# A two-layer transformer kernel: second layer's first-half scores by key pieces, the first piece placed by ScalarE, and the start-up zeros shared out

## The chip, the cores and the metric

The kernel runs on all 8 cores of one Trainium2 chip. Each core computes one of the 8 sequences of the batch, with the same program and no exchange between cores. The metric is the device time in microseconds of the slowest core. TensorE, VectorE, ScalarE and GpSimd are called PE, DVE, ACT and POOL in the profile's rows, and SP is the engine that only issues DMAs here.

## The reference, cut to what matters

Per sequence, x is 512 tokens by 128 features, float32, 16 heads of 8 features, 8 experts:

```
xn = layernorm(x)
s  = Wo0 . attention0(xn)      # q, k turned by position (rope), causal mask
g  = silu(xn + expert0[argmax of gate](xn))
x  = x + s * g
xn = layernorm(x)
s  = Wo1 . attention1(xn) + bo # biases on q, k, v; linear bias slope * (key - query); no mask
g  = silu(sum over the top 2 of 8 experts of share * W2.relu(W1.xn))
x  = x + s * g
```

The second layer has no mask, so every query needs all 512 keys for its softmax.

## The kernel before, in words

Tokens are handled in two halves of 256 (t = 0, 1), heads in 4 groups (g) of 4 members (m). Each head owns 32 partitions of a 128-partition operand: 24 rows hold q or k split into a coarse and a fine part (three products of 8 rows), rows 24 to 27 are fixed rows (-1, -1, and the key position twice), which carry the row maximum and the slope. `k_heads` (line 603) holds, for each head, the keys of the head on its own 32 partitions and zeros elsewhere, so that a product over 128 partitions gives the scores of one head.

The steps around the change, by their names in the program:

- `zero`: fills `k_heads` with zeros, 8 ACT copies of 128x1024 (line 951). `ones`: fills `v_ext`, layer 0 by POOL (line 1239), layer 1 by ACT (line 954).
- `fixed`: SP puts the fixed rows into `k_heads` with 4 DMAs (line 685) once all zeros are in; every score step comes after it.
- `ln`, `xn`, `xnT`: layer norm on DVE and POOL, PE transposes, ACT copies the result out (line 900). `proj`: q and k projections (line 741). `hi`/`lo`: the coarse and fine parts. `sel`: PE spreads them to head rows (lines 770 and 771); ACT or DVE copies the result to `q_rows`, and ACT copies keys either to `k_rows` (line 937), from which `kz` moves them to `k_heads` by 4 DMAs (line 698), or straight into `k_heads` by 4 copies of 24 rows (line 945, the "placed at once" groups).
- `s`: scores with queries on the partitions, only to find the row maximum (PE line 787; DVE lines 1171 and 1174). `mx`: POOL splits the maximum in two parts. `mT`: PE turns it and DVE adds it to the queries. `st`: the scores again with keys on the partitions (line 803), ACT takes the exponential (line 974), in layer 0 POOL masks the diagonal blocks (line 1263). `pv`: PE multiplies by the values (line 821). `oc`, `oT`, `onT`, `wo`, `res`: the way back to tokens.
- `gate`, `gate2`, `ohT`, `bc`, `xe`, `y0`: the gate's result is stored to DRAM, read back spread over 128 partitions (SP, line 709), multiplied by the tokens on POOL (line 1271), and used by PE (line 863). In layer 1 `h` and `y1` are the two expert products (lines 877 and 886), with ACT's relu between them (line 1001). `near`: four experts of layer 1 get their spread rows by PE and DVE instead (lines 869 and 1187).
- `warm`: PE products whose result is not used (line 734), put in where the plan leaves PE idle for more than `WARM_GAP`.

The order on each engine is not written by hand. `work()` (line 145) gives each step a duration, what it needs and a rank; `list_schedule()` (line 376) runs an event simulation of the engines with those numbers before the program is built, and always starts the step that could start soonest (within `SLACK`), of these the one of lowest rank. The order that comes out is fixed; on the chip each engine goes through its list in that order and waits at each step for its semaphores. `LOADED` and `ACT_FROM` are the times at which loads have landed and ACT is free in this simulation. `MOST` limits how many of the 7 PSUM banks each kind of step holds.

## Time and profile before

| | us |
|---|---|
| median of 3 runs (lowest, highest) | 175.98 (174.75, 176.6) |
| the profiled execution, its own time | 174.83 |
| its span, slowest core (all cores: 169.4 to 172.9) | 172.9 |
| PE busy in the span | 161.7 |
| DVE busy | 115.9 |
| ACT busy | 107.4 |
| POOL busy | 42.7 |

The span runs from the first to the last instruction of the slowest core, and 174.83 is the time of that same execution. PE's busy time includes its unused products, and it is a busy time of pipelined matmuls with modelled ends, so that it does not show by itself how dense PE is. The granted TensorE clock over the whole span was 0.98 on that core, and no die was behind the other (170.9 and 171.1 us in the median of their cores).

### The profile page before, as it was taken

Reading aid. Unit: us, or ns where it says so; the run is one execution under the profiler, and the core shown is the slowest. Engines: PE = TensorE matmul, PEld = TensorE weight load, DVE = VectorE, ACT = ScalarE, POOL = GpSimd, SP = SyncE. Lnnn points to the kernel's source line nnn. Section 1 sums busy time; section 2 is a strip of 40 time slices with the busy share of each in tenths; the row PEclk is TensorE's granted clock in tenths of the full one; section 3 lists DMA queues with packets and bytes.
Section 4 is the critical chain, followed back from the end, with each engine's and each line's share of the span. In section 5 each row is a group of like instructions: output and inputs, shape, how many; then the busy total and the mean of one; then the engine's idle time right before and its main releaser. Section 6 shows DMA issues by size and latency. Waiting matters only on the chain.

```text
span 172.9 us, 4012 instructions; the slowest of 8 cores (169.4 to 172.9 us)
## 1 busy us (share of the span) xinstructions
PE 161.7 (94%) x1245; PEld 123.2 (71%) x1245; DVE 115.9 (67%) x359; ACT 107.4 (62%) x240; POOL 42.7 (25%) x83
## 2 busy tenths in 40 slices
PE   7739999988999999999999999999999999999992
PEld 3438677755667687776985887788968977887741
DVE  6417769883678999385538888699937874962041
ACT  4996786430417676786547439598457935893740
POOL 5300001649780332320141003910000000400020
PEclk9996999996999999999999999999999999999999
DMA  5960212999910000001330326000000000001000
GB/s 154 217 224 10 25 40 44 158 206 317 285 74 6 0 4 0 0 4 22 71 123 4 70 33 210 6 0 0 4 0 6 0 0 4 0 0 33 1 0 30
DMA packets 6202, 10.30 MB, mean 60 GB/s; under 512 B 748, under 2 KB 4188, under 8 KB 5928
## 3 DMA queue, kind: packets, MB, share of 16 engines
q1 hardware_dynamic: 6032, 9.93, 22.9%
...
q10 hardware_dynamic: 152, 0.14, 0.2%
...
## 4 chain that ended last, share of the span: by engine, by line
PE 81%; DVE 7%; ACT 6%; DMA 2%; issue 2%; POOL 1%; ACTq 0%; DVEq 0%
PE bank L803 15%; PE bank L787 14%; PE bank L821 14%; PE bank L877 8%; PE bank L886 8%; PE bank L863 5%; PE bank L741 4%; ACT k_heads L951 3%; PE bank L830 2%; DVE bank L1171 2%; PE bank L795 2%; PE bank L751 2%; PE warm_ps L734 2%; DMA x_mid<-in_fixed 2%; PE bank L847 1%
## 5 line engine op out<-in xcount | busy, mean ns | idle before, releaser
L974 ACT ACTIVATE probs<-bank 128x512 f32<-128x512 f32 (+1 forms) x112 | 55.9, 573 | 15.9 <-PE bank L803 12.2
L787 PE MATMUL bank<-k_heads,q_rows 128*128 128x512 f32 (+3 forms) x128 | 50.9, 437 | 0.0
L1174 DVE TENSOR_REDUCE row_max<-bank 128x1 f32<-128x512 f32 x64 | 42.1, 687 | 10.8 <-PE bank L787 10.4
L803 PE MATMUL bank<-q_maxed,k_heads 128*128 128x256 f32 x224 | 39.6, 287 | 0.0
L803 PEld LDWEIGHTS bank<-q_maxed,k_heads 128*128 128x128 f32 x224 | 35.5, 190 | 5.2 <-issue 1.5
L1171 DVE CUSTOM_DVE_ANT_0 bank<-bank,in_second_s 128x256 f32<-128x256 f32 (+1 forms) x64 | 29.9, 516 | 5.4 <-PE bank L787 5.3
L787 PEld LDWEIGHTS bank<-k_heads,q_rows 128*128 128x128 f32 x128 | 22.7, 192 | 5.4 <-issue 3.4
L821 PE MATMUL bank<-probs,v_ext 128*32 128x256 f32 (+1 forms) x448 | 25.6, 367 | 0.0
L1001 ACT ACTIVATE hid<-bank 128x256 f32<-128x256 f32 x32 | 12.4, 388 | 17.3 <-PE bank L877 16.7
L1254 POOL CAST max_part<-row_max 128x8 fp32r<-128x8 f32 x16 | 3.2, 198 | 78.4 <-DVE row_max L1174 46.5
L1271 POOL TENSOR_TENSOR spread<-xnT,spread 128x256 f32<-128x256 f32 (+1 forms) x20 | 18.5, 947 | 10.2 <-DMA spread<-expert_rows 7.7
L821 PEld LDWEIGHTS bank<-probs,v_ext 128*32 128x32 f32 x448 | 13.6, 109 | 9.3 <-issue 1.9
L886 PE MATMUL bank<-hid,in_w_s 128*128 128x256 f32 x64 | 18.8, 385 | 0.0
L877 PE MATMUL bank<-spread,in_w_s 128*128 128x256 f32 x64 | 18.1, 380 | 0.0
L734 PE MATMUL warm_ps<-warm_in 128*128 128x384 bf16 x61 | 15.4, 375 | 1.2 <-DVE warm_in L1018 1.2
L983 ACT COPY o_sb<-bank 128x256 f32<-128x256 f32 x16 | 6.0, 378 | 16.9 <-PE bank L821 16.9
L1263 POOL TENSOR_SCALAR_AFFINE_SELECT probs<-probs 128x512 f32<-128x512 f32 x16 | 10.0, 647 | 9.1 <-ACT probs L974 9.1
L877 PEld LDWEIGHTS bank<-spread,in_w_s 128*128 128x128 f32 x64 | 11.1, 190 | 1.1
L886 PEld LDWEIGHTS bank<-hid,in_w_s 128*128 128x128 f32 x64 | 10.6, 189 | 1.4 <-ACT hid L1001 0.5
L863 PE MATMUL bank<-spread,in_expert_s 128*128 128x512 f32 x16 | 9.4, 675 | 1.6 <-POOL spread L1271 1.6
L734 PEld LDWEIGHTS warm_ps<-warm_in 128*128 128x128 bf16 x61 | 6.1, 110 | 5.8 <-issue 2.6
L1179 DVE TENSOR_TENSOR q_maxed<-bank,q_rows 128x256 fp32r<-128x256 f32 x16 | 6.7, 418 | 5.2 <-PE bank L795 5.1
...
## 6 DMA issues: line engine op xcount, KB each, us to landing
...
in_rope_s<-in_rope SPq DMA_DIRECT2D x1, 512.0 KB, 7.5
in_expert_s<-in_expert SPq DMA_DIRECT2D x1, 512.0 KB, 10.5
...
```

The lines of the kernel that those rows point to most:

```text
L734: pe.matmul(warm_ps[:, 0:WARM_COLUMNS], warm_in[:, 0:P], warm_in[:, 0:WARM_COLUMNS], start=True, stop=True)
L787: mm = pe.matmul(bank[:, c:c + n], q_rows[:, g, P * qb:P * qb + P], k_heads[:, g, m, 0:n], start=True, stop=True)
L803: mm = pe.matmul(bank[:, c:c + queries(t, q0)], k_heads[:, g, m, P * kb:P * kb + P], q_maxed[:, g, q0:HCOLS * (t + 1)], start=True, stop=True)
L821: mm = pe.matmul(bank[ROWS * m:ROWS * m + ROWS, HCOLS - n:HCOLS], v_ext[l][:, kb, MEMBERS * g + m, :], probs_of(l, g, t)[:, i, m, c:c + n] ...
L863: pe.matmul(bank[:], col["expert0"][:, D * e:D * e + D], spread[e][:], start=e == 0, stop=e == E - 1)\
L877: pe.matmul(bank[:, 0:HCOLS], col["w1"][:, c], spread[e][:, cols_of(t)], start=True, stop=True).then_inc(full, 1)
L886: pe.matmul(bank[:, 0:HCOLS], col["w2"][:, c], hid_of(t, e, f)[:], start=first, stop=last).then_inc(y1_step.sem, 1)
L974: nc.scalar.activation(probs_of(l, g, t)[:, i, m, 0:n], W.bank(step)[:, 0:n], ACT.Exp, scale=1.0 / SQRT_DK)\
L1001: nc.scalar.activation(hid_of(t, e, f)[:], W.bank(step)[:, 0:HCOLS], ACT.Relu).then_inc(W.free_sem(step), 1)
L1171: ins = dve.tensor_tensor_reduce(out=scores, in0=scores, in1=col["causal"][:, SEQ - n:SEQ], scale=1.0, scalar=LOWEST, op0=ALU.add, op1=ALU ...
L1174: ins = dve.tensor_reduce(most, scores, AX.X, ALU.max)
L1271: nc.gpsimd.tensor_tensor(spread[e][:, c], xnT[l][:, c], spread[e][:, c], ALU.mult).then_inc(xe_done.sem, 1)
```

## The change

- Layer 1, first half of the queries: the scores for the row maximum are computed for two query blocks and one half of the keys at a time (`by_piece`), where before it was one query block and all keys. PE does two products of 256 columns in place of one of 512, DVE reduces both at once into `piece_max`, and a new DVE step ahead of `mx` takes the larger of the two pieces. A step of the first piece needs only the first half of the keys, and the two pieces are ordered separately (`s0`, `s1`), the first with a rank lowered by `early`.
- Layer 1, first half of the keys: all four groups are placed at once by ACT (16 copies of 24x256), and `kz(1, 0)` is gone. The second half is as before.
- Zeros: ACT does groups 0 and 1 (4 copies), POOL groups 2 and 3 (2 memsets of 128x2048) after the second half's layer norm. The fixed rows are moved by two steps of 4 DMAs, for group 0 and for groups 1 to 3. ACT's two loads at the start change places. The ones of layer 1 wait for a key step of layer 0.
- The planner's numbers: `ACT_FROM`, the spread's landing time in layer 0 (5.2 to 7.6), slacks, `WARM_GAP`, nearly all ranks, and `MOST` of kind O from 4 to 3.

```diff
--- before.py
+++ after.py
@@ -29,6 +29,7 @@
 
 TERM_ROW, MAX_ROW, SLOPE_ROW = 0, 24, 26
 FIXED_ROWS = 4
+FIXED_FOR = ((0,), (1, 2, 3))
 TERMS = (("hi", "hi"), ("hi", "lo"), ("lo", "hi"))
 
 
@@ -42,7 +43,8 @@
 NEAR = 4
 
 
-S_PARTS = ([[[(1, 0), (0, 256)]], [[(3, 0)], [(2, 0)]]], [[[(HALF * t + n, 0)] for n in range(HALF)] for t in HALVES])
+
+S_PARTS = ([[[(1, 0), (0, 256)]], [[(3, 0)], [(2, 0)]]], [[[(n, HCOLS * n) for n in range(HALF)] for _ in HALVES], [[(HALF + n, 0)] for n in range(HALF)]])
 
 T_PARTS = ([[[(0, 0, 0), (1, 256, 128)]], [[(0, 0, 256), (1, 256, 256)], [(2, 0, 256), (3, 256, 384)]]],
            [[[(HALF * n, 0, HCOLS * t), (HALF * n + 1, 256, HCOLS * t)] for n in range(HALF)] for t in HALVES])
@@ -70,7 +72,16 @@
 
 def placed_at_once(l, n, g, t):
 
-    return n == "k" and ((t == 0 and g < 2) if l == 0 else (g, t) == (0, 1))
+    return n == "k" and ((t == 0 and g < 2) if l == 0 else 0 in (g, t))
+
+
+def zero_steps(g):
+
+    return [(ACT_E, ("zero", 0, g, i)) for i in range(2)] if g < 2 else [(POOL, ("zero", 0, g, None))]
+
+
+def fixed_with(g):
+    return next(n for n, groups in enumerate(FIXED_FOR) if g in groups)
 
 
 def moved_groups(l, t):
@@ -84,6 +95,10 @@
 
 def keys_of(l, qb):
     return P * (qb + 1) if l == 0 else SEQ
+
+
+def by_piece(l, t):
+    return l == 1 and t == 0
 
 
 def key_pieces(l, t):
@@ -120,25 +135,25 @@
 SWITCH, RELOAD, DRAIN = 0.1, 0.105, 0.17
 LOADED = {"x0": 3.9, "x1": 4.2, "qk": 5.2, "rope": 7.9, "rows": 9.0, "gatev": 10.3, "second": 12.0, 
           "expert0": 14.0, "w1": 45.0, "w2": 50.0}
-ACT_FROM = 2.7
+ACT_FROM = 4.0
 XE_FROM = 0.475
 XE_EVERY = 0.718
 GATE_OPS = (5, 16)
 SHARE_OP = 12
-WARM_GAP = 0.291
+WARM_GAP = 0.324
 WARM_COLUMNS = 384
 WARM_FROM, WARM_PRODUCT, COLD_PRODUCT = 1.2, 0.163, 0.3
-SLACK = {PE: 0.012, ACT_E: 0.0, DVE: 0.0, POOL: 0.166, SP: 0.0}
-STICK = 0.0
+SLACK = {PE: 0.012, ACT_E: 0.024, DVE: 0.193, POOL: 0.0, SP: 0.0}
+STICK = 0
 RANK = {
-    "k": (-64.51, -0.07), "mT": (-77.72, -79.43), "layer": 100.0, "chain": (-125.33, -236.04),
-    "lo": (-103.8, 8.61), "sel": (82.41, -44.39), "mx": (-108.74, -11.06), "st": (-34.22, -26.05),
-    "pv": (-7.71, -125.24), "oc": (-153.58, -32.34), "oT": (-329.59, 103.63), "v": (112.86, 15.19),
-    "gate": (6.35, -85.64), "gate2": (26.62, 158.52), "gate2_each": (28.67, 99.86), "bc": (19.91, 27.89),
-    "xe": (-2.36, -2.6), "xe_each": (-2.5, 70.68), "y0": (-2.02, 7.51), "h": (1.38, 38.65), "y1": (0.88, -0.17),
-    "hid": 44.48, "slopes": -6.56, "gating": (-125.05, 112.6), "tail": (108.26, 265.01),
-    "reader": (-75.76, 110.09), "piece": 20.91, "kz": (49.89, 134.55), "fixed": -118.35, "path": 55.89,
-    "near": 28.26, "near_each": 7.71, "later": -41.95, "zero": 74.04, "ones": (-208.5, 180.2),
+    "k": (-68.13, -32.06), "mT": (-28.57, -93.93), "layer": 100.0, "chain": (-187.82, -213.06),
+    "lo": (-49.8, -12.05), "sel": (132.49, -32.61), "mx": (-115.9, -8.16), "st": (-59.39, -0.64),
+    "pv": (-20.28, -31.49), "oc": (-232.38, 9.06), "oT": (-357.12, 225.73), "v": (138.33, 3.65),
+    "gate": (137.82, -105.73), "gate2": (-8.13, 136.28), "gate2_each": (95.33, 131.68), "bc": (9.47, -24.94),
+    "xe": (-2.01, -57.93), "xe_each": (-26.33, 129.51), "y0": (0.89, 121.11), "h": (2.11, -0.84),
+    "y1": (-1.35, -0.11), "hid": 63.85, "slopes": -56.85, "gating": (-192.19, 86.02), "tail": (164.65, 186.64),
+    "reader": (-46.48, 63.37), "piece": -23.88, "kz": (75.92, 178.23), "fixed": -75.24, "early": 70.41,
+    "path": 53.74, "near": -0.08, "near_each": 2.09, "later": -64.66, "zero": 118.06, "ones": (-141.89, 146.68),
 }
 
 
@@ -155,11 +170,13 @@
 
     add(("slopes", 1), RANK["slopes"], ["rows", (("s", 0, 0, 0, 0), DVE)], (DVE, 1.15))
     for g in range(GROUPS):
-        for i in range(2):
-            add(("zero", 0, g, i), RANK["zero"] + 2 * g + i, [ACT_FROM], (ACT_E, 1.03))
-    add(("fixed", 0), RANK["fixed"], [(("zero", 0, g, i), ACT_E) for g in range(GROUPS) for i in range(2)], (SP, 0.7 * MEMBERS), (QUEUE, 2.3))
+        for engine, step in zero_steps(g):
+            add(step, RANK["zero"] + 2 * g + (step[3] or 0), [ACT_FROM] if engine == ACT_E else [(("ln", 0, 1), POOL)],
+                (engine, 1.03 if engine == ACT_E else 1.85))
+    for n, groups in enumerate(FIXED_FOR):
+        add(("fixed", 0, n), RANK["fixed"] + n, [(step, engine) for g in groups for engine, step in zero_steps(g)], (SP, 0.75 * MEMBERS), (QUEUE, 2.3))
     for l in LAYERS:
-        add(("ones", l), RANK["ones"][l], [], (POOL, 1.85) if l == 0 else (ACT_E, 1.85))
+        add(("ones", l), RANK["ones"][l], [(("sel", 0, "k", 1, 0), ACT_E)] if l else [], (POOL, 1.85) if l == 0 else (ACT_E, 1.85))
         b, soon = RANK["layer"] * l, RANK["reader"][l]
         for t in HALVES:
             r = b + RANK["chain"][l] + RANK["piece"] * t * l
...
@@ -262,17 +280,22 @@
         sequence = [(t, g) for t in HALVES for g in range(GROUPS)]
         for n, (t, g) in enumerate(sequence):
             pieces = key_pieces(l, t)
-            rows = [(("fixed", 0), QUEUE), (("sel", l, "q", g, t), sel_reader("q", g))] + [(("sel", l, "k", g, piece), ACT_E) if placed_at_once(l, "k", g, piece) else (("kz", l, piece), QUEUE)
-                                                               for piece in pieces]
+            def rows_for(i):
+                keys = (i,) if by_piece(l, t) else pieces
+                return [(("fixed", 0, fixed_with(g)), QUEUE), (("sel", l, "q", g, t), sel_reader("q", g))] + \
+                       [(("sel", l, "k", g, k), ACT_E) if placed_at_once(l, "k", g, k) else (("kz", l, k), QUEUE) for k in keys]
+
             base = b + MEMBERS * n
             for m in range(MEMBERS):
                 for i, blocks in enumerate(S_PARTS[l][t]):
                     step = ("s", l, t, MEMBERS * g + m, i)
-                    columns = [keys_of(l, qb) for qb, _ in blocks]
-                    add(step, base + m + i / len(S_PARTS[l][t]), rows + follow("s", step), (PE, COLUMN * sum(columns)),
+                    columns = [SEQ] if by_piece(l, t) else [keys_of(l, qb) for qb, _ in blocks]
+                    early = RANK["early"] if by_piece(l, t) and i == 0 else 0
+                    add(step, base + m + i / len(S_PARTS[l][t]) - early, rows_for(i) + follow("s1" if by_piece(l, t) and i else "s0", step),
+                        (PE, COLUMN * sum(columns)),
                         (DVE, sum(0.106 + 0.001 * c for c in columns) + 0.14 if l == 0 else 0.69))
             scored = [(("s", l, t, MEMBERS * g + m, i), DVE) for i in range(len(S_PARTS[l][t])) for m in range(MEMBERS)]
-            add(("mx", l, g, t), base + MEMBERS + RANK["mx"][l], scored, (POOL, 0.48))
+            add(("mx", l, g, t), base + MEMBERS + RANK["mx"][l], scored, *((DVE, 0.2),) * by_piece(l, t), (POOL, 0.48))
             add(("mT", l, g, t), base + MEMBERS + RANK["mT"][l], [(("mx", l, g, t), POOL)], (PE, 0.22), (DVE, 0.42),
                 reader=base + MEMBERS + soon)
             for i, blocks in enumerate(T_PARTS[l][t]):
...
@@ -335,7 +358,7 @@
 KIND = {"s": "S", "st": "T", "O": "O", "Y": "Y",
         **{k: "W" for k in ("xnT", "proj", "gate", "v", "ohT", "sel", "mT", "oT", "onT", "wo", "h", "gT", "near")}}
 BANKS = 7
-MOST = {"S": 2, "T": 3, "W": 4, "O": 4, "Y": 2}
+MOST = {"S": 2, "T": 3, "W": 4, "O": 3, "Y": 2}
 
 
 def holder(step):
...
@@ -679,17 +704,23 @@
                         sp.dma_start(packed[n][:], packs[n]).then_inc(loaded[n], 16)
                 if kind == "fixed":
                     sp.wait_ge(fixed_cast, 1)
-                    sp.wait_ge(*heads_zeroed.at(last_of(ACT_E, [("zero", 0, g, i) for g in range(GROUPS) for i in range(2)])))
+                    groups = FIXED_FOR[step[2]]
+                    for g in groups:
+                        engine = zero_steps(g)[0][0]
+                        sp.wait_ge(*heads_zeroed[engine].at(last_of(engine, [s for _, s in zero_steps(g)])))
                     for m in range(MEMBERS):
                         rows = slice(ROWS * m + MAX_ROW, ROWS * m + MAX_ROW + FIXED_ROWS)
-                        sp.dma_start(k_heads[rows, :, m, :].bitcast(F32), fixed_r[:].bitcast(F32).unsqueeze(1).to_broadcast([FIXED_ROWS, GROUPS, SEQ]))\
-                          .then_inc(fixed_in, 16)
+                        sp.dma_start(k_heads[rows, groups[0]:groups[-1] + 1, m, :].bitcast(F32),
+                                     fixed_r[:].bitcast(F32).unsqueeze(1).to_broadcast([FIXED_ROWS, len(groups), SEQ]))\
+                          .then_inc(fixed_in[step[2]], 16)
                 elif kind == "kz":
                     t = step[2]
                     c, moved = cols_of(t), moved_groups(l, t)
                     sp.wait_ge(*W.emptied(last_of(ACT_E, [("sel", l, "k", g, t) for g in moved])))
                     if l == 0:
-                        sp.wait_ge(*heads_zeroed.at(last_of(ACT_E, [("zero", 0, g, i) for g in moved for i in range(2)])))
+                        for g in moved:
+                            engine = zero_steps(g)[0][0]
+                            sp.wait_ge(*heads_zeroed[engine].at(last_of(engine, [s for _, s in zero_steps(g)])))
                     else:
                         for g in moved:
                             sp.wait_ge(*W.filled(last_of(PE, [("st", 0, g, 1, i, m) for i in range(len(T_PARTS[0][1])) for m in range(MEMBERS)])))
@@ -773,18 +804,18 @@
                 elif kind == "s":
                     t, h, i = step[2:]
                     g, m = divmod(h, MEMBERS)
-                    if step == steps_of(PE, ("s",))[0]:
-                        pe.wait_ge(fixed_in, 16 * MEMBERS)
+                    if l == 0:
+                        pe.wait_ge(fixed_in[fixed_with(g)], 16 * MEMBERS)
                     pe.wait_ge(*W.emptied(("sel", l, "q", g, t)))
-                    for piece in key_pieces(l, t):
+                    for piece in (i,) if by_piece(l, t) else key_pieces(l, t):
                         if placed_at_once(l, "k", g, piece):
                             pe.wait_ge(*W.emptied(("sel", l, "k", g, piece)))
                         else:
                             pe.wait_ge(k_moved[l][piece], 16 * MEMBERS)
                     W.take(pe, step)
                     for qb, c in S_PARTS[l][t][i]:
-                        n = keys_of(l, qb)
-                        mm = pe.matmul(bank[:, c:c + n], q_rows[:, g, P * qb:P * qb + P], k_heads[:, g, m, 0:n],
+                        keys = cols_of(i) if by_piece(l, t) else slice(0, keys_of(l, qb))
+                        mm = pe.matmul(bank[:, c:c + keys.stop - keys.start], q_rows[:, g, P * qb:P * qb + P], k_heads[:, g, m, keys],
                                        start=True, stop=True)
                     mm.then_inc(full, 1)
                 elif kind == "mT":
...
@@ -1163,7 +1196,10 @@
                     if step == steps_of(DVE, ("s",))[0]:
                         dve.wait_ge(loaded["second"], 16)
                     dve.wait_ge(*W.filled(step))
-                    for qb, c in S_PARTS[l][t][i]:
+                    if by_piece(l, t):
+                        ins = dve.tensor_reduce(piece_max[:, i, g, :, m], W.bank(step)[:].rearrange("p (k n) -> p k n", k=HALF),
+                                                AX.X, ALU.max)
+                    for qb, c in [] if by_piece(l, t) else S_PARTS[l][t][i]:
                         n = keys_of(l, qb)
                         scores, most = W.bank(step)[:, c:c + n], row_max[:, g, qb, m:m + 1]
                         if l == 0:
@@ -1173,6 +1209,12 @@
                         else:
                             ins = dve.tensor_reduce(most, scores, AX.X, ALU.max)
                     ins.then_inc(W.free_sem(step), 1)
+                elif kind == "mx":
+                    g, t = step[2:]
+                    b = blocks_of(t)
+                    for i in HALVES:
+                        dve.wait_ge(*W.emptied(last_of(DVE, [("s", l, t, MEMBERS * g + m, i) for m in range(MEMBERS)])))
+                    dve.tensor_tensor(row_max[:, g, b], piece_max[:, 0, g], piece_max[:, 1, g], ALU.max).then_inc(max_merged.sem, 1)
                 elif kind == "mT":
                     g, t = step[2:]
                     dve.wait_ge(*W.filled(step))
@@ -1237,6 +1279,8 @@
                 kind, l = step[0], step[1]
                 if kind == "ones":
                     nc.gpsimd.memset(v_ext[0][:], 1.0).then_inc(ones_set[0].sem, 1)
+                elif kind == "zero":
+                    nc.gpsimd.memset(k_heads[:, step[2]].rearrange("p m n -> p (m n)").bitcast(F32), 0.0).then_inc(heads_zeroed[POOL].sem, 1)
                 elif kind == "ln":
                     b = blocks_of(step[2])
                     if step == steps_of(POOL, ("ln",))[0]:
@@ -1248,7 +1292,10 @@
                     g, t = step[2:]
                     if step == steps_of(POOL, ("mx",))[0]:
                         pool.wait_ge(zeroed, 1)
-                    pool.wait_ge(*W.emptied(last_of(DVE, [("s", l, t, MEMBERS * g + m, i) for m in range(MEMBERS) for i in range(len(S_PARTS[l][t]))])))
+                    if not by_piece(l, t):
+                        pool.wait_ge(*W.emptied(last_of(DVE, [("s", l, t, MEMBERS * g + m, i) for m in range(MEMBERS) for i in range(len(S_PARTS[l][t]))])))
+                    else:
+                        pool.wait_ge(*max_merged.at(step))
                     b = blocks_of(t)
                     hi, lo = (max_part[:, g, b, :, MAX_ROW + n] for n in range(2))
                     nc.gpsimd.tensor_copy(hi, row_max[:, g, b]).then_inc(max_hi_done.sem, 1)
```

## Rows read from the trace of the kernel before

**Rows 1.** Chain of waits at the start: start us, us, engine, output, line.

```profile
1.22 2.70 DMA x_mid<-in_fixed
...
4.56 1.81 ACT v_ext L954
6.37 4.72 ACT k_heads L951 x5
11.09 0.27 ACT xnT L900
11.50 4.29 PE bank L741 x12
```

**Rows 2.** Timeline of the first 24 us: start us, us, engine, line, operation.

```profile
0.78 0.40 ACTq L890 DMA_DIRECT2D x_in<-in_x  x1
...
1.31 1.80 POOL L1239 MEMSET v_ext<- 128x2048 f32 x1
...
1.68 0.43 SPq L674 DMA_DIRECT2D in_rope_s<-in_rope  x1
...
4.66 1.42 POOL L1245 TENSOR_TENSOR ln_rstd<-ln_var,neg_half 128x2 f32<-128x2 f32 x2 [1.55 <-DVE ln_var L1090]
...
5.42 1.31 DVE L1097 TENSOR_SCALAR xn<-x_in,ln_mv,ln_rstd 128x128 f32<-128x128 f32 x4
...
12.28 0.85 DVE L1115 TENSOR_TENSOR probs<-bank,in_rope_s 128x256 f32<-128x256 f32 x2 [5.56 <-PE bank L741]
...
15.07 3.28 SPq L685 DMA_DIRECT2D k_heads<-fixed_r  x4
...
22.17 0.67 PE L787 MATMUL bank<-k_heads,q_rows 128*128 128x256 f32 x4
```

**Rows 3.** DMA issues of the first 25 us: KB each, median us to landing.

```profile
in_rope_s<-in_rope SPq DMA_DIRECT2D x1, 512.0 KB, 7.5
```

**Rows 4.** Stretches: us, busy (count) of PE, PEld, DVE, ACT, POOL; PE clock, DMA.

```profile
10.00:15.00 5.00, 3.50 (x11) 2.97 (x12) 2.03 (x5) 5.00 (x9) 0.00 (x0) 0.77 0.35 117
...
40.00:50.00 10.00, 10.00 (x44) 6.41 (x46) 6.62 (x21) 2.24 (x5) 8.98 (x13) 0.83 0.81 261
...
80.00:95.00 15.00, 14.68 (x80) 11.56 (x81) 9.22 (x34) 8.79 (x26) 3.48 (x5) 1.00 0.25 63
...
110.00:120.00 10.00, 10.00 (x61) 8.81 (x60) 9.57 (x18) 8.75 (x20) 2.97 (x6) 1.00 0.00 1
```

**Rows 5.** Timeline from 24 to 50 us, around the expert product of layer 0.

```profile
31.01 4.25 SPq L709 DMA_DIRECT2D spread<-expert_rows  x7
...
38.30 1.26 POOL L1271 TENSOR_TENSOR spread<-xnT,spread 128x512 f32<-128x512 f32 x1 [2.52 <-ACT probs L974]
39.71 1.76 PE L863 MATMUL bank<-spread,in_expert_s 128*128 128x512 f32 x2 [1.65 <-POOL spread L1271]
```

**Rows 6.** Chain of waits inside layer 1.

```profile
88.90 0.43 PE bank L741 x2
...
103.23 0.47 PE bank L803 x4
103.71 0.24 PE bank L787
```

**Rows 7.** PE's unused products, 70 to 95 us, grouped by line and shape.

```profile
L734 PE MATMUL warm_ps<-warm_in 128*128 128x384 bf16 x10 | 2.3, 328 | 0.0
```

**Rows 8.** Timeline from 66 to 86 us: SP's keys of layer 1's first half.

```profile
79.93 3.28 SPq L698 DMA_DIRECT2D k_heads<-k_rows  x4
```

**Rows 9.** Groups by line and shape: busy us, mean ns, idle before, releasers.

```profile
L1174 DVE TENSOR_REDUCE row_max<-bank 128x1 f32<-128x512 f32 x64 | 42.1, 687 | 10.8 <-PE bank L787 10.4
...
L945 ACT CAST k_heads<-bank 24x256 fp32r<-24x256 f32 x12 | 4.4, 364 | 0.1
...
L937 ACT CAST k_rows<-bank 128x256 fp32r<-128x256 f32 x13 | 4.1, 381 | 0.6 <-PE bank L771 0.3 <-ACT o_sb L983 0.2
...
L1194 DVE RECIPROCAL o_rcp<-bank 128x8 f32<-128x8 f32 x16 | 3.2, 200 | 9.2 <-PE bank L830 9.2
```

27 lines of the change are left out of this document (16 added, 11 removed).

## The prediction

> **What bounds the kernel now.** I read the two dies first: they agree, so no disturbance has to be allowed for. Then the stretches [rows 4]. From 95 us on PE is the bound: in 110 to 120 us it is busy 10.00 of 10 us, and its steps follow each other at their own pace, four 256-column products in 0.47 us and one 512-column product in 0.24 us [rows 6]. Work that is only moved inside that part gains nothing. Before it the rows show three places where PE's order, and not PE's work, costs time.
>
> The first is the start. In the chain of waits [rows 1] ACT is free at 4.56 us, fills the ones of layer 1 (1.81 us) and then writes five of the eight zero blocks (4.72 us, 0.944 each) before it copies the first turned tokens out at 11.09. Meanwhile PE stands, and in 10 to 15 us its granted clock is 0.77 on average, a mix of the two levels 2.4 and 1.2 GHz, with PE busy 3.50 of 5 us [rows 4]. The planner's list has ACT free far earlier than it is, so it packed the zeros in front.
>
> The second is the expert product of layer 0: seven spread loads are issued only from 31.01, GpSimd can start its second multiplication at 38.30, PE idles 1.65 us for it, and the clock of 40 to 50 us is 0.83 [rows 4, 5].
>
> The third is the passage between the layers: ten unused products stand between 70 and 95 us, busy 2.3 us together [rows 7], and PE idles another 15 - 14.68 = 0.32 us in 80 to 95 us [rows 4]. The scores of layer 1 cannot start before the second half of the keys exists, though VectorE has 15 - 9.22 = 5.8 us free there.
>
> **The change part by part.** The sum goes against the profiled execution, 174.83 us; the median of the three runs is 175.98, or 1.15 more, and is added at the end.
>
> *The turned tokens.* The ones leave the path, and four zero blocks are left for ACT. ACT's small load is issued at the place of the first one, 0.78 in place of 1.22 [rows 1, 2], so ACT is free at 4.56 - 0.44 = 4.12. With all four zeros ahead, 4 x 0.944 = 3.78, it comes to the copy at 7.90 in place of 11.09: 3.2 us earlier. VectorE can't use all of it: the rope table is issued at 1.68 and takes 7.5 us [rows 2, 3], so it lands at 9.18, and VectorE's first rope product moves from 12.28 to 9.2, which is 3.1 us. I take -3.1; if contention makes the table later, less, but not under -2.5 (a landing at 9.8).
>
> *The clock.* The twelve first projection products take 4.29 us [rows 1], 0.358 each; two at full clock take 0.43 [rows 6], 0.215 each. PE no longer stands for four microseconds before them, so 12 x 0.143 = 1.7 us of PE time goes. VectorE waits for only a part of these products; I take -1.0, ends 0 and -1.7.
>
> *The ones of layer 1* come back after a key step of layer 0, as one ACT operation of 1.81 us among ACT's key copies or exponentials. What waits behind it is the next exponential. Ends 0 and +1.8; ACT has idle time after 15 us and only one step can be hit, so I take +0.5.
>
> *Zeros on GpSimd.* Two memsets of the shape that takes 1.80 us [rows 2], after the second half's layer-norm power on GpSimd at 4.66 + 1.42 = 6.08: done at 9.7 if nothing else comes first. GpSimd has nothing to do in 10 to 15 us (0.00 busy) [rows 4], so this costs 0. If the order put them in front of the row maxima it would cost 3.6.
>
> *Fixed rows in two steps* add four DMAs to SP's queue, 3.28 / 4 = 0.82 each [rows 2]. The first set can be issued from about 6 us, the second from 9.7, and SP is through at 13.0, where before it was at 15.07 + 3.28 = 18.35. The first score step is to be at about 18 us. Cost 0; if the second set stands between the key moves and the gate's store, +3.3 for everything behind that store.
>
> One rule of the skill speaks against the memsets. The row: VectorE's four normalizations take 1.31 us together and the first of them ran beside GpSimd's power, which lasts until 6.08 [rows 2], with no visible wait. The Trainium skill, page "SBUF — State Buffer", section "Who interferes with whom", says that VectorE operations in a two-port mode, among which a tensor_scalar can be, and GpSimd exclude each other for a whole instruction. No row here shows such a blocking.
>
> *The stall at 38 us.* The planner now takes 7.6 us for a spread to land, so the expert products will stand later in PE's order. At stake are 1.65 us of idle time and, at a clock of 0.83 over 10 us, 1.7 us: 3.3 us together [rows 4, 5]. VectorE and GpSimd also pace this stretch (GpSimd is busy 8.98 of 10 us), so I take -1.0, ends 0 and -3.3.
>
> *Scores by pieces.* PE does 64 products of 256 columns for 32 of 512. The nearest row is the other score product, same sizes and a weight load each: two in 0.235 us against 0.24 for one of 512 [rows 6]. Cost 0, ends -0.2 and +0.5. VectorE's reductions stay 32 of 0.69 us [rows 9]; four small maxima are new, priced by the reciprocal of as few elements, 0.20 us, so 0.8 us [rows 9]. VectorE is busy 9.57 of 10 us in 110 to 120 [rows 4], but PE is the tighter, so half counts: +0.4, ends 0 and +0.8.
>
> *Keys placed by ACT.* Sixteen copies of 0.364 us for four of 0.381 [rows 9]: 5.8 - 1.5 = +4.3 us of ACT, most of it between 78 and 95 us. ACT is idle 15 - 8.79 = 6.2 us in 80 to 95 [rows 4], which covers it; without this cover +4.3. In return SP loses four issues, 3.28 us from 79.93 [rows 8], behind which the gate's store and the spreads of layer 1 are queued: these come up to 3.3 us earlier. Cost 0.
>
> *Scores earlier.* Sixteen first-piece steps need no second half, so up to 16 x 0.687 = 11 us of VectorE's work can move into the 5.8 us that it has free before 95 us, and PE has score products to do in place of unused ones. At stake are 2.3 + 0.3 = 2.6 us [rows 4, 7]; I take -1.5, ends 0 and -2.6, since the chain from the layer's residual to the keys stays. What is late next is PE itself.
>
> Sum: -3.1 - 1.0 + 0.5 - 1.0 + 0.4 - 1.5 = -5.7, which gives 169.1 and, with the 1.15, 170.3. All orders are dealt anew by the planner and not every step will land as well as before: of the six terms the stall and the passage are the least certain, and I charge 0.7 for orders that come out worse (the two instructions of one expert product at half clock take 1.76 us, 0.88 each [rows 5]; the charge is somewhat less than one of them). **Forecast: 171.0 us.**
>
> **The rivals.**
>
> *Slower: first-piece scores run back to back.* Place: PE's order between 82 and 98 us. The first piece is ranked ahead, and a score step takes PE 0.235 us but VectorE 0.687, with two banks between them. Where no expert or projection step stands between two of them, PE stands 0.45 us; sixteen in a row cost 7.2 us, and after such idling the clock falls as it did at 40 us, 1.7 us more. 171.0 + 8.9 = 179.9. Against it: the list has expert steps ready in that stretch. It decides over 177.7 from (177.7 - 171.0 - 1.7) / 0.45 = 11 steps in a row.
>
> *No change that can be told.* SP's second set of fixed rows, or the key moves, stand ahead of the gate's store. The spreads then land 3.3 us later than planned and PE waits for them in order, at 38 us minus what the start gained. The stall keeps its price, 1.0, and grows by 3.3: 171.0 + 4.3 = 175.3. For it: the trace of before has just this pattern [rows 5].
>
> *The memsets block VectorE.* As a mechanism of this kernel: the second half's normalizations wait for one memset or for both, until 7.9 or 9.7, and their turned tokens reach PE 1.8 to 3.6 us later, against a rope table that lands at 9.18 anyway. What is not hidden is 0 to 1.5 us, so 172.5. This is the outcome by the rule named above.
>
> *All three losses vanish.* With the far ends, -3.1 - 1.7 - 3.3 - 2.6 = -10.7 and nothing given back: 165.3.
>
> **How the numbers follow.** Measurement can tell about 1% from no change here, so the bounds are 174.2 and 177.7. Chances: forecast 0.57 (168 to 174), memsets block 0.05, larger gain 0.10, no change 0.16, slower 0.12. Faster is 0.57 + 0.05 + 0.10 = 0.72. The range from 167.5 to 176.8 takes in the forecast, the memset case and nearly all of the no-change case; it leaves out the slower rival (0.12) and some 0.07 of the larger gain.
>
> **What would show it.** In the changed kernel's trace the first turned tokens are copied at 7 to 8.3 us with at most four zero blocks before, VectorE's first rope product is near 9.2, the first score product is at 18 to 19 in place of 22.17 [rows 2], and the clock of 10 to 20 us is 1.00. PE doesn't idle over 1 us for the second spread. Score products with 256 columns of layer 1 stand before 92 us minus the start's gain, at 0.12 us each, and fewer than ten unused products stand in the passage. I am wrong if the first score moves by less than 2 us, if a GpSimd wait of over 2 us remains in PE's order, or if PE's products before the second half's keys are spaced by 0.69 us.

## The result, and the profile after

The changed kernel takes 182.81 us (median of 4 runs, 180.18 to 183.07) beside 175.37 us for the kernel before (174.66 to 176.6). The ratio is 1.035, 95% interval 1.019 to 1.051; a second group of runs gave 182.77 us and 1.032 (1.023 to 1.041). So it is slower, where I forecast 171.0 us, and the range of 167.5 to 176.8 missed it.

The profiled execution of the changed kernel lasted 180.18 us, and its two dies ran at different clocks, so I compare cores and not the mean. The list of its cores (span, mean granted TensorE clock):

```profile
core 0: 178.2 us, clock 0.960
core 1: 178.0 us, clock 0.958
...
core 4: 172.9 us, clock 1.000
...
core 6: 173.3 us, clock 1.000
```

There are two effects in it. Cores 4 and 6 kept the full clock and still took 172.9 and 173.3 us, no less than the kernel before. The others fell to the lower level on the way and took up to 5.5 us more. The kernel's time is that of the slowest of eight. In the second group's profile no core kept the full clock (0.943 to 0.971) and they took 176.3 to 179.6 us, so this is not the mark of one execution.

The start, on core 4 of the changed kernel (timeline: start us, us, engine, line, operation):

```profile
3.80 3.88 ACT L983 CAST k_heads<-warm_in 128x1024 fp32r<-128x1024 bf16 x4
5.66 0.49 DVE L1116 BATCH_NORM_STATS2 ln_stat<-x_in 128x6 f32<-128x128 f32 x2 [1.16 <-DMA x_in<-in_x]
7.31 3.69 POOL L1283 MEMSET k_heads<- 128x2048 f32 x2
7.40 1.86 DVE L1130 TENSOR_SCALAR xn<-x_in,ln_mv,ln_rstd 128x128 f32<-128x128 f32 x2 [0.33 <-POOL ln_rstd L1289]
7.58 0.36 ACT L931 COPY xnT<-bank 128x256 f32<-128x256 f32 x1
9.34 0.41 PE L762 MATMUL bank<-ident,xn 128*128 128x128 f32 x2 [1.55 <-DVE xn L1130]
10.07 2.32 PE L772 MATMUL bank<-xnT,in_qk_s 128*128 128x256 f32 x10
20.99 0.67 PE L818 MATMUL bank<-k_heads,q_rows 128*128 128x256 f32 x4
```

ACT is through with four zero blocks at 7.6 and copies the first turned tokens at 7.58, as forecast, 3.5 us earlier than before [rows 1]. But PE's list has the transposes of the second half ahead of the first projection. The second half's load lands late (5.66), and its normalization, two operations of 0.33 us, lasts 1.86 us beside a GpSimd memset. So the projection stands at 10.07, and VectorE's first rope product at 10.78 in place of the 9.2 of the prediction. The first score stands at 20.99, against 22.17 [rows 2], only 1.2 us earlier. On core 1, which lost the clock there, it stood at 22.97, later than before.

There is a second reason for the late first score, and it lies in PE's list as well. Between the projection and the first score it has 13 `sel` steps (PE lines 801 and 802 here), where the kernel before has 6. What they cost is read off in the third group below.

The next place on the same core is the five small slope operations, which now stand behind 14 score steps in VectorE's list (behind 4 in the kernel before):

```profile
31.94 0.55 DVE L1136 CAST slope_hi<-slope_s 128x4 fp32r<-128x4 f32 x1
32.44 2.50 POOL L1318 TENSOR_TENSOR spread<-xnT,spread 128x512 f32<-128x512 f32 x2
32.53 1.20 DVE L1138 TENSOR_TENSOR slope_lo<-slope_s,slope_hi 128x4 f32<-128x4 f32 x1
33.77 1.19 DVE L1140 TENSOR_TENSOR slope_both<-slope_lo,slope_hi 128x4 f32<-128x4 f32 x1
35.60 0.68 PE L834 MATMUL bank<-q_maxed,k_heads 128*128 128x256 f32 x4 [2.30 <-DVE q_maxed L1221]
```

An operation on 4 elements lasts 1.2 us, as long as one of GpSimd's spread products (2.50 for two), and PE idles 2.30 us behind it. The old stall of 1.65 us at 39.71 [rows 5] is gone, and this one has come in its place.

The clock, on core 0 (stretches: us; busy and count of PE, PEld, DVE, ACT, POOL; PE clock, DMA share, GB/s):

```profile
20.00:30.00 10.00, 9.62 (x52) 7.83 (x50) 6.68 (x33) 7.25 (x18) 0.41 (x2) 0.69 0.30 81
```

On cores 4 and 6 the same ten microseconds read 1.00, on the other six 0.50 to 0.69. Three marks divide the span: the first score product, the second half's residual of layer 0 (the kernel's passage between the layers), and the end.

| core, clock | first score | residual | end | score to residual | residual to end |
|---|---|---|---|---|---|
| before, core 2, 0.99 | 22.25 | 80.86 | 169.4 | 58.6 | 88.5 |
| changed, core 4, 1.00 | 20.99 | 83.75 | 172.9 | 62.8 | 89.1 |
| changed, core 0, 0.96 | 22.77 | 89.18 | 178.2 | 66.4 | 89.0 |

The start gains 1.3 us against this core, layer 0 loses 4.2 us, the rest loses 0.6 us, and a core that loses its clock loses a further 1.8 us at the start and 3.6 us in layer 0.

### The profile page after: what moved, and what is told of

Same layout as the page of the kernel before. It is cut to its first block, busy times and chain, and to the rows that moved or that the text cites. A ratio compares the mean times of both kernels' runs of the same rounds, so it can differ in the third digit from the quotient of the medians.

```text
span 178.4 us, 4064 instructions; the slowest of 8 cores (172.9 to 178.4 us)
## 1 busy us (share of the span) xinstructions
PE 167.8 (94%) x1270; PEld 128.4 (72%) x1270; DVE 121.7 (68%) x363; ACT 108.2 (61%) x248; POOL 46.4 (26%) x85
## 4 chain that ended last, share of the span: by engine, by line
PE 78%; DVE 12%; ACT 4%; DMA 2%; issue 1%; POOL 1%; ACTq 0%; DVEq 0%
PE bank L834 15%; PE bank L818 14%; PE bank L852 13%; PE bank L917 7%; PE bank L908 7%; PE bank L894 4%; PE bank L772 4%; DVE piece_max L1200 3%; DMA x_in<-in_x 2%; PE bank L801 2%; PE warm_ps L765 2%; PE bank L782 2%; DVE bank L1207 2%; PE bank L861 2%; PE bank L826 2%; DVE xn L1130 2%
## 5 line engine op out<-in xcount | busy, mean ns | idle before, releaser
L818 PE MATMUL bank<-k_heads,q_rows 128*128 128x256 f32 (+3 forms) x160 | 50.8, 387 | 0.0
L834 PE MATMUL bank<-q_maxed,k_heads 128*128 128x256 f32 x224 | 46.1, 309 | 2.7 <-DVE q_maxed L1221 2.7
L1207 DVE CUSTOM_DVE_ANT_0 bank<-bank,in_second_s 128x256 f32<-128x256 f32 (+2 forms) x64 | 30.2, 515 | 7.6 <-PE bank L818 7.2
L818 PEld LDWEIGHTS bank<-k_heads,q_rows 128*128 128x128 f32 x160 | 28.2, 201 | 6.6 <-issue 4.5
L1210 DVE TENSOR_REDUCE row_max<-bank 128x1 f32<-128x512 f32 x32 | 21.3, 689 | 14.8 <-PE bank L818 14.2
L852 PE MATMUL bank<-probs,v_ext 128*32 128x256 f32 (+1 forms) x448 | 26.3, 368 | 0.3 <-POOL probs L1310 0.3
L1200 DVE TENSOR_REDUCE piece_max<-bank 128x2 f32<-128x512 f32 x32 | 21.0, 687 | 1.4 <-PE bank L818 1.0
L852 PEld LDWEIGHTS bank<-probs,v_ext 128*32 128x32 f32 x448 | 13.1, 109 | 9.9 <-issue 1.9
L908 PE MATMUL bank<-spread,in_w_s 128*128 128x256 f32 x64 | 19.0, 380 | 0.0
L908 PEld LDWEIGHTS bank<-spread,in_w_s 128*128 128x128 f32 x64 | 11.2, 189 | 1.3 <-issue 0.2
L977 ACT CAST k_heads<-bank 24x256 fp32r<-24x256 f32 x28 | 10.2, 363 | 0.7 <-PE bank L802 0.2
```

The lines of the kernel that those rows point to most:

```text
L818: mm = pe.matmul(bank[:, c:c + keys.stop - keys.start], q_rows[:, g, P * qb:P * qb + P], k_heads[:, g, m, keys], start=True, stop=True)
L834: mm = pe.matmul(bank[:, c:c + queries(t, q0)], k_heads[:, g, m, P * kb:P * kb + P], q_maxed[:, g, q0:HCOLS * (t + 1)], start=True, stop=True)
L852: mm = pe.matmul(bank[ROWS * m:ROWS * m + ROWS, HCOLS - n:HCOLS], v_ext[l][:, kb, MEMBERS * g + m, :], probs_of(l, g, t)[:, i, m, c:c + n] ...
L908: pe.matmul(bank[:, 0:HCOLS], col["w1"][:, c], spread[e][:, cols_of(t)], start=True, stop=True).then_inc(full, 1)
L1200: ins = dve.tensor_reduce(piece_max[:, i, g, :, m], W.bank(step)[:].rearrange("p (k n) -> p k n", k=HALF), AX.X, ALU.max)
L1207: ins = dve.tensor_tensor_reduce(out=scores, in0=scores, in1=col["causal"][:, SEQ - n:SEQ], scale=1.0, scalar=LOWEST, op0=ALU.add, op1=ALU ...
```

## The experiments

Each group of runs has its own runs of the kernel before, so times of different groups are compared by their ratio to it. "Planned anew" means that the planner made new lists; where it isn't said, all lists are kept apart from the edit shown.

### First group: the blocks and the clock

**The changed kernel again.** 

> The changed kernel once more, as the control of this group. Theory (clock and blocks): cores whose granted clock stays at 1.00 end near 173 us, cores that fall to 0.50 between 20 and 35 us end near 178 to 181, and with eight cores some always fall, so 180 to 183. Rival (a disturbance of one die in the first measurement): 175 to 177, all cores near 173.

 Measured: 182.77 us, ratio 1.032. The theory holds: in the four executions the cores at 1.00 end at 171.7 to 173.7 us, and the slowest core is one that fell.

**Slopes earlier** (slopes_early).

```diff
+ORDER[DVE].remove(("slopes", 1))
+ORDER[DVE].insert(ORDER[DVE].index([s for s in ORDER[DVE] if s[0] == "s"][8]), ("slopes", 1))
```

> Only the slopes step moves in VectorE's list, from behind 14 score steps to behind 8, where the kernel before had it in time (GpSimd quiet). Theory (VectorE's five small operations are blocked by GpSimd's spread products, 3.75 us in place of 1.0): they take about 1.0 us again, PE's wait of 2.3 us near 35 us goes, undisturbed cores end 2 to 3 us earlier (near 170.5), the slowest near 178 to 180. Rival (VectorE has slack there): the operations are short again and the end does not move by more than 0.5 us.

 Measured: 178.67 us, ratio 1.015 (1.006 to 1.024), 4.1 us less than the changed kernel in the same group. (The kernel before has the step behind 4 score steps, not behind 8 as the expectation says; it is early enough in either place.) On core 5, clock near 1.00, the operations are short again:

```profile
26.75 0.16 DVE L1140 TENSOR_TENSOR slope_lo<-slope_s,slope_hi 128x4 f32<-128x4 f32 x1
```

From score to residual this core takes 62.0 us, 0.8 less than core 4 of the changed kernel. On cores that lose the clock the gain is larger: 63.3 us on core 1 here, against 66.0 on the same core before the move. That agrees with PE's wait lengthening what the clock costs, but it was not measured by itself. So most of the 4.1 is not the wait itself; it is seen only on cores that lose the clock.

**A clean start besides** (clean_start).

```diff
                 elif kind == "zero":
+                    pool.wait_ge(*xn_done.at(("xn", 0, 1)))
...
-            act.dma_start(fixed_s, fixed).then_inc(fixed_loaded, 16)
             act.dma_start(x_in[:, blocks_of(1)], x[:, blocks_of(1)]).then_inc(x_loaded[1], 16)
+            act.dma_start(fixed_s, fixed).then_inc(fixed_loaded, 16)
```

> As slopes_early, and besides the memsets of GpSimd wait until the second half's normalization is done, and ACT's load of the second half is issued first again. Theory: the second half's normalization takes 0.6 us and not 1.86, starts about 1.2 us earlier, PE's first projection stands near 8.5 in place of 10.07, and the end comes 1.5 us before slopes_early. Rival (the rope table at 9.2 and the zeros on ACT bound the start anyway): first score step less than 0.5 us earlier.

 Measured: 175.63 us, ratio 0.996 (0.992 to 1.000), another 3.0 us less, twice what the theory said. The first projection stands at 8.4 to 9.2 us on all cores and the first score at 19.4 to 20.2. So the two mends give back 7.1 us, all that the change had lost. They leave no gain. The projection now stands where the prediction wanted it, and the first score still comes 1.3 to 2.1 us later than the 18.1 that it had. On core 7, clock 1.00, the score to residual time is 61.9 us, still 3.3 more than before. And the clock still falls between 20 and 30 us, to 0.52 to 0.66 on seven of the eight cores, so that fall does not come from the two blocks alone.

**More unused products.**

```diff
-WARM_GAP = 0.324
+WARM_GAP = 0.15
```

> Only WARM_GAP goes from 0.324 to 0.15: 102 unused products in place of 54, the order of all other steps as in the changed kernel. Theory (PE's thin stretches before 25 us let the clock fall): fewer cores fall to 0.50 between 20 and 35 us, the slowest core ends 3 to 5 us earlier, near 176 to 178. Rival (the falls have nothing to do with PE's own activity): as many cores fall, and the time is the same or 1 us longer through the added products.

 Measured: 182.53 us, ratio 1.037 (1.029 to 1.044): no change against the changed kernel's 182.77. Both theories are half right. The stretch of the same core and time shows the clock kept:

```profile
20.00:30.00 10.00, 9.89 (x73) 7.32 (x72) 6.69 (x33) 8.19 (x21) 0.41 (x2) 1.00 0.13 30
```

This is core 0, and all eight cores read 1.00 in it. So the fall follows PE's own activity. But the first score came later (21.7 to 24.7 us), and two cores with a mean clock of 0.997 and 0.999 still ended at 176.5 and 176.6 us, 3.6 more than core 4 of the changed kernel: in a fixed list the 48 added products cost as much as the clock gave back.

### Second group: what the parts are worth

**Only the start-up part** (start_clean), with the numbers of before, the two mends of the start, and no pieces (planned anew).

```diff
-RANK, SLACK, WARM_GAP, MOST, spread's landing: new
+as in the kernel before
-S_PARTS, placed_at_once, by_piece: new
+as in the kernel before
```

> The kernel before with only the start-up part of the change (zeros shared, fixed rows in two moves, later ones, ACT_FROM), its own ranks, slacks and bank limits, memsets behind the second half's normalization and ACT's loads in their old order; no pieces. Theory (the start gains about 2.5 us when nothing blocks it, and the new order of layer 0 with early pieces gives it back): first score near 19.5, second residual 2 to 2.5 us earlier than before, time 173 to 174. Rival (the start's gain is always absorbed in layer 0, whatever the order): 175 to 176.5.

 Measured: 171.31 us, ratio 0.969 (0.963 to 0.975), and 170.18 us, ratio 0.962 (0.956 to 0.969) when it was run again. This beats both kernels. Timeline of its core 6:

```profile
5.44 1.30 DVE L1130 TENSOR_SCALAR xn<-x_in,ln_mv,ln_rstd 128x128 f32<-128x128 f32 x4
6.80 3.55 POOL L1284 MEMSET k_heads<- 128x2048 f32 x2 [0.70 <-DVE xn L1130]
8.75 2.40 PE L772 MATMUL bank<-xnT,in_qk_s 128*128 128x256 f32 x10 [1.13 <-ACT xnT L931]
17.45 0.66 PE L818 MATMUL bank<-k_heads,q_rows 128*128 128x256 f32 x4
76.25 0.42 DVE L1270 TENSOR_TENSOR x_mid<-in_expert_s,x_in 128x256 f32<-128x256 f32 x1
```

The first score stands at 17.45, 4.7 us earlier than before [rows 2], and from it to the residual it takes 58.8 us, from there to the end at 164.6 us 88.4: the old times. What the start gains goes through to the end.

**Only ACT's list reordered** in the kernel before: four zero blocks, the two copies, four zero blocks, and the ones later.

```diff
+ORDER[ACT_E]: zeros[:4], xnT(0,0), xnT(0,1), zeros[4:], ..., sel(0,k,1,0), ones(1), ...
```

> The kernel before, the planner's lists untouched, but ACT's list reordered by hand: four zero blocks, both copies of turned tokens, the other four zero blocks, and the ones of layer 1 behind a key step. All zeros stay on ACT. Theory (as for start_clean): turned tokens copied near 8.4, first score 1.5 to 2.5 us earlier, time 173 to 174.5. Rival (absorbed): 175 to 176.5.

 Measured: 175.87 us, ratio 0.997 (0.994 to 1.000): hardly a gain. The projection does stand at 8.5 to 9.0, but the other zero blocks now stand in front of the keys' coarse part, and the fixed rows wait for all eight (core 4):

```profile
9.64 3.88 ACT L965 CAST k_heads<-warm_in 128x1024 fp32r<-128x1024 bf16 x4
13.43 0.71 ACT L923 CAST k_hi<-probs 128x256 fp32r<-128x256 f32 x2
...
13.62 3.29 SPq L699 DMA_DIRECT2D k_heads<-fixed_r  x4
```

and among its waits (who waited for whom: us in total, times, longest us):

```profile
PE bank L801 <- DMA k_heads<-fixed_r: 1.5, 1, 1.5
```

On core 4 the first score waits 1.5 us for the fixed rows; on all cores it comes at 20.7 to 21.4, about 1.2 us earlier than before. Even this gain does not reach the end: the clock between 20 and 30 us, 1.00 on all eight cores of the kernel before, is 0.66 to 0.93 here, and the score to residual time is 61.4 to 62.7 us against 58.6 to 62.3. So it takes GpSimd's share of the zeros, or a move of the fixed rows that does not wait for ACT's last one, to reach the 4.7 us. Which of the two counts was not tried, and start_clean has new lists besides, while this kernel keeps the old ones.

**The early rank taken away** (planned anew).

```diff
-"early": 70.41
+"early": 0.0
```

> clean_start with the lowered rank of the first-piece scores taken away (early 70.41 to 0), planned anew. Theory (first-piece scores ahead of the residual take VectorE and PE time from the chain that ends layer 0): fewer layer 1 score products before the second residual, which comes 1 to 2 us earlier after the first score; the end moves by less, 0 to -1 us, since the scores have to be made later. Rival (the early scores pay): the end is 1 to 2 us later than clean_start.

 Measured: 175.39 us, ratio 0.995 (0.990 to 1.000). It doesn't test what it was made for: as many score products of layer 1 stood before the residual on PE as in clean_start. Up to the residual the lists are the same, so it says only that this rank doesn't decide which scores stand early, and that what it changes behind the residual is worth nothing.

**The keys moved by DMA again** (keys_by_dma), pieces kept (planned anew).

```diff
-    return n == "k" and (... if l == 0 else 0 in (g, t))
+    return n == "k" and (... if l == 0 else (g, t) == (0, 1))
```

> clean_start with the first half's keys of layer 1 moved by DMA again (one copy per group and four DMAs in place of sixteen copies), pieces kept, planned anew. Theory (the 4.3 us of ACT are covered): the time is that of clean_start within 1 us, or up to 1 us longer since the first scores wait for the DMAs. Rival (ACT's copies hold up the passage between the layers): 1 to 3 us shorter.

 Measured: 183.63 us, ratio 1.044 (1.035 to 1.052). Neither theory foresaw it. The residual came at 78.6 to 81.3 us, earlier than in clean_start, which agrees with the rival's reason; on core 0, clock 1.00, it is 58.8 us from score to residual, as in the kernel before. The end came 4.5 us later at least: new lists, not the moved keys alone. These lists also have none of the layer 1 scores ahead of the residual, where clean_start has seven. A change planned anew with ranks that were not made for it measures the planner as much as the change.

### Third group: the table, and the two mends

**Pieces with the old numbers** (pieces_clean, planned anew). 

> start_clean plus the scores by pieces and the keys placed by ACT, with the ranks, slacks and limits of before (early 70.41 added), planned anew. Together with start_clean, clean_start and numbers_clean it makes a table of two factors: pieces or not, old or new planner numbers. Theory (the pieces themselves save nothing where PE is the bound, and cost an added maximum and a poorer fill): 1 to 5 us over start_clean's 171.3. Rival (only the new numbers are bad): within 1 us of start_clean or below.

 Measured: 182.71 us, ratio 1.039 (1.026 to 1.053).

```diff
 start_clean's numbers, with "early": 70.41
+S_PARTS, placed_at_once, by_piece: as in the changed kernel
```

**The new numbers without pieces** (numbers_clean, planned anew). 

> clean_start without pieces and without the added key copies, with the new ranks, slacks and limits, planned anew. Theory (new numbers and pieces belong together, and neither saves): 174 to 178, near clean_start's 175.6. Rival (the numbers are good and the pieces bad): near start_clean's 171.3.

 Measured: 186.57 us, ratio 1.052 (1.030 to 1.074).

```diff
 clean_start's numbers
-S_PARTS, placed_at_once, by_piece: as in the changed kernel
+as in the kernel before
```

| ratio to before, clean start | no pieces | pieces and keys by ACT |
|---|---|---|
| old planner numbers | 0.969 | 1.039 |
| new planner numbers | 1.052 | 0.996 |

Where the time goes is read from the same three marks, with the first projection as a fourth, on the core of each run that is quickest from score to residual (us):

| kernel, core, clock | projection to first score | first score to residual | residual to end |
|---|---|---|---|
| old numbers, no pieces (start_clean), core 0, 1.00 | 8.7 | 58.7 | 88.4 |
| old numbers, pieces (pieces_clean), core 6, 1.00 | 8.7 | 61.4 | 97.5 |
| new numbers, no pieces (numbers_clean), core 4, 0.99 | 11.0 | 58.8 | 102.0 |
| new numbers, pieces (clean_start), core 7, 1.00 | 11.0 | 61.9 | 88.8 |

The first column goes with the numbers: the old ones put 6 `sel` steps ahead of the first score, the new ones 13, and that is 2.3 us, on every core of these four runs. The second, on these quickest cores, goes with the pieces and the keys placed by ACT, 2.7 to 3.1 us, with either numbers; the other cores of each run, most of them at a lower clock, spread by 2 to 6 us. The third is long where numbers and pieces don't match, by 9 to 14 us.

Numbers and pieces belong together; each alone is far worse. My rival of the second run is refuted: the new numbers are not good by themselves. The best pair with pieces loses 0.027, or 4.7 us, to the best without.

**start_clean without the memsets' wait.**

```diff
-                    pool.wait_ge(*xn_done.at(("xn", 0, 1)))
```

> start_clean without the wait in front of the memsets; ACT's loads in their old order. Theory (GpSimd's memset blocks VectorE's normalization when it starts first): the second half's normalization lasts over 1 us on the cores where the memset starts before its last operation, the first projection comes up to 1.5 us later there, time 171.5 to 173. Rival (with the load in its old order VectorE is always through in time): the time of start_clean within 0.5 us.

 Measured: 174.03 us, ratio 0.988 (0.983 to 0.994), against 0.969 and 0.962 with the wait, so 3.4 to 4.6 us for the block in a good order. The normalizations last 4.30 us on all eight cores. The timeline of core 4 shows it whole:

```profile
5.43 4.30 DVE L1130 TENSOR_SCALAR xn<-x_in,ln_mv,ln_rstd 128x128 f32<-128x128 f32 x4
6.04 3.55 POOL L1283 MEMSET k_heads<- 128x2048 f32 x2
9.82 0.66 PE L762 MATMUL bank<-ident,xn 128*128 128x128 f32 x2 [2.77 <-DVE xn L1130]
```

4.30 us for what takes 1.30: the last of them ends when both memsets are done. Five of the eight cores then lost the clock between 0 and 20 us as well; with the wait none did.

**start_clean with ACT's loads in the changed order.**

```diff
+            act.dma_start(fixed_s, fixed).then_inc(fixed_loaded, 16)
             act.dma_start(x_in[:, blocks_of(1)], x[:, blocks_of(1)]).then_inc(x_loaded[1], 16)
-            act.dma_start(fixed_s, fixed).then_inc(fixed_loaded, 16)
```

> start_clean with ACT's loads in the changed order (fixed rows first, then the second half of the tokens), the memsets still behind the normalization. Theory (the second half of the tokens lands 1 to 2 us later and PE's list has its transposes before the projections): the first projection and everything behind it 0.5 to 1.5 us later, time 172 to 173.5. Rival (ACT's zeros hide it): start_clean within 0.5 us.

 Measured: 170.74 us, ratio 0.973 (0.954 to 0.993). No difference from start_clean can be told, which is what the rival says; but the interval is wide, and on cores 2, 3, 5 and 6 the first projection stood at 9.3 to 9.7 us, against 8.4 to 9.1 in start_clean. So of clean_start's two mends the memsets' wait is the one that is shown to count.

### Fourth group: what gives the gain back

**start_clean again** as the base. 

> start_clean once more, as the base of this group: 170.5 to 172 us, 0.965 to 0.975 of before.

 Measured: 170.18 us, ratio 0.962, a little under the expected ratio.

**The shape alone** (shape_only), in start_clean's unchanged lists.

```diff
+S_PARTS = (S_PARTS[0], [[[(n, HCOLS * n) for n in range(HALF)] for _ in HALVES], S_PARTS[1][1]])   # after planning
+ORDER[DVE].insert(at + 1, ("mx", 1, g, 0))     # behind the last score step of each group
```

> start_clean's lists unchanged; only the 32 score steps of layer 1's first half become two products of 256 columns over half the keys, and VectorE gets the added maximum of each group behind the group's last step. Theory (the shape costs next to nothing, order is what counts): start_clean + 0.3 to +1.5 us. Rival (the doubled weight loads and the added steps are a cost of their own): +2 us or more.

 Measured: 171.31 us, ratio 0.968 (0.961 to 0.976): 1.1 us over the base, within both intervals. The pieces as such are cheap.

**The shape, and the keys by ACT**, in the same lists.

```diff
+ORDER[SP].remove(("kz", 1, 0))
+the kernel's placed_at_once: also (n == "k" and l == 1 and t == 0)
```

> shape_only, and ACT places all first-half keys of layer 1 at once (16 copies for 4, no DMA move), at the places that the lists have. Theory (covered by ACT's idle time): within 0.7 us of shape_only. Rival (ACT's copies stand ahead of the gate's and the queries' copies on the passage between the layers): +2 to +4 us over shape_only, PE idle or unused near 73 to 80 us.

 Measured: 179.58 us, ratio 1.016 (1.010 to 1.023): 8.3 us over shape_only, more than twice the rival's upper end. Timeline of core 2:

```profile
70.26 6.03 ACT L994 CAST k_heads<-bank 24x256 fp32r<-24x256 f32 x16 [0.17 <-ACT o_sb L1033]
76.32 0.36 ACT L1010 COPY ohT<-bank 8x256 f32<-8x256 f32 x1
76.73 0.79 PE L917 MATMUL bank<-ohT,ident 8*128 8x256 f32 x1 [2.76 <-ACT ohT L1010]
```

and the stretch from 75 us on the same core, with the columns as above:

```profile
75.00:80.00 5.00, 3.27 (x10) 2.56 (x10) 1.05 (x3) 2.82 (x8) 0.00 (x0) 0.50 0.10 27
```

Sixteen copies in a row hold ACT for 6.03 us; the gate's copy waits behind them, PE idles 2.76 us for it, and its clock falls to the lower level. In this order the copies are not covered at all: from the first half's residual to the second half's it takes 26.9 us on this core, and 18.6 in shape_only, which is the whole 8.3. The changed kernel's planner spreads the copies out, so it does not pay this price in full. What it pays is read in the next run.

**The early scores behind the residual**, in clean_start (planned anew; PE's list is the same up to step 200, apart from the scores and the unused products).

```diff
-rows_for(i) + follow(...)
+rows_for(i) + ([(("res", 0, 1), DVE)] if by_piece(l, t) else []) + follow(...)
```

> clean_start with one need added in the planner: first-piece scores of layer 1 come behind the second residual. Seven of them stood before it in PE's list; everything else up to there keeps its order. Theory (they take VectorE and PE time from the chain that ends layer 0): the second residual comes 1 to 3 us sooner after the first score (61.9 to 59 to 61), the end moves by -1 to +1.5 us since the scores are made later. Rival (the order of layer 0 itself is what is slow): 61.9 stays within 0.5 us, the end is later by 1 to 3 us.

 Measured: 181.03 us, ratio 1.022 (1.016 to 1.029). On core 5, clock near 1.00, score to residual is 60.9 us, 1.0 less than in clean_start, but on core 6, clock 1.00, it is 62.0, no less. The lists first differ behind the first half's residual, so that is the mark to count from: from it to the second half's residual it takes 19.8 us on all eight cores here, and 20.1 on all eight of clean_start (18.6 on seven of the eight in the kernel before). The early scores cost 0.3 us there. Residual to end is 93.9 in place of 88.8: making them late cost 5.1 us, but in lists that the planner dealt anew behind the residual, so part of the 5.1 may be those lists.

Why only 0.3, the two chains of waits say (start us, us, engine, output, line). In the changed kernel, core 4, the chain that ends in the residual runs through VectorE's reductions of the seven early scores, 4.0 us of them, behind which attention's own steps stand:

```profile
77.89 1.89 DVE piece_max L1200 x3
79.78 0.12 DVE o_rcp L1236
...
80.15 1.74 DVE piece_max L1200 x3
...
83.75 0.44 DVE x_mid L1270
```

With these away (this run, core 5), it runs along ACT, through three of the four groups of key copies of layer 1, four copies of 0.36 us in each:

```profile
72.58 0.36 ACT k_heads L979
...
77.62 0.37 ACT k_heads L979
78.01 0.37 ACT ohT L995
...
80.76 0.43 DVE x_mid L1272
```

So both parts of the change hold up the end of layer 0, side by side, and taking one away leaves the other. The lists of these kernels have 1.2 to 1.5 us more between the two residuals than the kernel before, and the copies stand there in all of them.

## Why the prediction was wrong

*The turned tokens (-3.1).* The copy came at 7.58, my 7.90 was good. The step failed behind it: I went from the first copy to VectorE's rope product and left out that PE's fixed list has the second half's transposes in between. And I subtracted the gain from the old first score, 22.17, as if the way from the projection to it kept its steps; it has 13 `sel` steps in place of 6, which is 2.3 us by the table of four kernels. Measured: projection at 9.0 to 11.2 over the cores, first score at 19.9 to 23.0, not 18.1, and 19.4 to 20.2 with the projection at 8.4 to 9.2.

*Zeros on GpSimd (0).* This is the step that failed first: the term stood at nothing, and it measured 3 us and more. I found GpSimd idle and looked only for work that waits on GpSimd. The blocking that I gave a chance of 0.05 decided: normalizations of 1.86 us for 0.6, and of 4.30 for 1.30, beside memsets of 1.8 us. The Trainium skill, page "SBUF — State Buffer", section "Who interferes with whom", says that VectorE in a two-port mode and GpSimd exclude each other for a whole instruction, and these runs agree with it. The row that I put against it showed VectorE beside a power, not beside a memset. Its rival had a cost of 0 to 1.5 us; with the wait taken out of an otherwise good kernel it was 3.4 to 4.6.

*The orders that come out worse (0.7 for all).* This is the second term that was mis-sized. The five slope operations moved from behind 4 score steps to behind 14, beside GpSimd's spread products. I did not price the move of a step by what runs beside it in its new place. It cost 4.1 us of the kernel's time.

*The clock (-1.0).* Early projections at full clock did come true on some cores (1.00 in 10 to 20 us on cores 3 to 7), but then six of the eight fell between 20 and 35 us. The sum had no term for a later fall, and the cores that fell ended up to 5.5 us later.

*The stall at 38 us (-1.0)* went, and 2.30 us came at 33.3 in its place.

*Keys placed by ACT (0).* I covered 4.3 us with 6.2 us of idle time of 80 to 95. Twelve of the copies stand before 81, ahead of what PE waits for; idle time somewhere in a stretch is no cover. In start_clean's lists they cost 8.3 us. In the new lists they and the early scores together cost 1.2 to 1.5 us between the residuals; how much of it is the copies was not measured by itself.

*Scores by pieces (+0.4)*: 1.1 us measured, above my end of 0.8, but the intervals don't tell it from 0.4. *Scores earlier (-1.5)* brought nothing: 0.3 us lost at layer 0's end, and residual to end 0.6 us longer than before. The ones of layer 1 (+0.5) were not measured by themselves.

*The rivals.* The slower one, first-piece scores back to back, did not happen: they mostly stand with one to three other steps between them, and PE was busy 9.79 of 10 us in 80 to 90 on core 4. The result was slower by another way, two blocks of VectorE by GpSimd, 7.1 us together. The bare start-up part, made clean, gives 170 to 171 us, which was my forecast for the whole; that is chance. My terms for the start came to -3.6 us, and it measured -5.1 and -6.2. Of my three signs of being wrong two came true: the first score moved by 1.2 us, and PE waits 2.30 us behind GpSimd's products.

*What stays open.* clean_start on a core with the full clock needs 61.9 us from score to residual against 58.6. Of the 3.3, 1.5 lie between the two residuals, where the early scores and ACT's key copies stand, and 1.8 before the first half's residual (the row maximum of the fifth group comes 22.6 us after the first score, against 21.4 before, that of the fourth at the same time). In numbers_clean and keys_by_dma, which have the new numbers too, the fifth maximum comes at 21.4, so the numbers by themselves don't delay it; what does was not tried. Nor was it tried which PE activity ahead of 20 us lets the clock fall there, and the runs can't say what the best ranks for the pieces would reach.
